# New timetables for all pairs, own ones for the first and the last, and set-up work in another order, in a normalisation, attention and feed-forward kernel

**Profile.** How to read it: one execution, slowest core, us unless ns; L and a number is a source line. 1 busy time by engine, 2 the same in 40 slices (tenths; PEclk the granted TensorE clock), 3 DMA queues, 4 the chain that set the end, 5 groups by cost and what they waited for, 6 DMA issues and landing times.

```text
span 1034.2 us, 29123 instructions
## 1 busy us (share of the span) xinstructions
PE 964.5 (93%) x10716; PEld 605.8 (59%) x10716; DVE 790.7 (76%) x1328; ACT 793.5 (77%) x2810; POOL 688.5 (67%) x683
## 2 busy tenths in 40 slices
PE   4799999999999999999999999999999999999876
PEld 2465565656656565655757566565665656565463
DVE  4776987778777887769878798778877788785942
ACT  3795878878688786987779786887868878698751
POOL 4845895469854795658946588556984579574650
PEclk9898999999999999999999999999999999999998
DMA  6000000000000000000000000000000000000000
GB/s 198 2 2 1 2 2 2 12 2 2 12 3 12 2 2 12 3 12 2 12 1 3 12 2 12 2 12 1 3 11 3 12 2 2 12 3 2 2 12 11
DMA packets 14935, 10.65 MB, mean 10 GB/s; under 512 B 3491, under 2 KB 14029, under 8 KB 14797
## 3 DMA queue, kind: packets, MB, share of 16 engines
q1 hardware_dynamic: 10572, 6.70, 2.2%
q10 hardware_dynamic: 4224, 2.10, 0.7%
HBM read 6.69 MB, written 2.10 MB: 9 GB/s over the span
## 4 chain that ended last, share of the span: by engine, by line
PE 49%; POOL 24%; ACT 11%; issue 9%; DVE 6%; DMA 0%; POOLq 0%; SPq 0%; DVEq 0%; ACTq 0%
PE ps L1093 8%; ACT PROB L605 8%; POOL AN L513 7%; POOL PROB L520 7%; POOL AN L494 7%; PE ps L1016 6%; PE ps L1067 5%; PE ps L973 5%; PE ps L1050 4%; PE ps L931 3%; PE ps L1100 2%; PE ps L964 2%; PE ps L937 2%; PE ps L1085 2%; PE ps L944 2%
## 5 line engine op out<-in xcount | busy, mean ns | idle before, releaser
L520 POOL TENSOR_TENSOR PROB<-PROB,RSUM 128x1024 f32<-128x1024 f32 x160 | 301.5, 1895 | 171.7 <-DVE RSUM L794 171.7
L605 ACT ACTIVATE PROB<-ps,NMAX 128x128 f32<-128x128 f32 (+1 forms) x1024 | 387.4, 428 | 36.5 <-DVE NMAX L781 30.9
L605 ACT ACTIVATION_READ_ACCUMULATOR PROB<-ps,NMAX 128x1 f32 x1024 | 246.7, 242 | 0.0
L781 DVE TENSOR_REDUCE NMAX<-ps 128x8 f32<-128x1024 f32 (+1 forms) x160 | 193.3, 1217 | 51.1 <-PE ps L973 34.4
L1016 PE MATMUL ps<-CONST,PROB 128*128 128x128 f32 x1280 | 188.2, 280 | 10.9 <-POOL PROB L520 5.8
L1016 PEld LDWEIGHTS ps<-CONST,PROB 128*128 128x128 f32 x1280 | 144.1, 142 | 70.8 <-issue 57.9
L494 POOL TENSOR_TENSOR AN<-AN,T 128x1024 f32<-128x1024 f32 x64 | 151.2, 2362 | 8.8 <-DVE AN L759 8.8
L931 PE MATMUL ps<-WQKV,H 128*128 128x512 f32 x256 | 125.7, 614 | 9.1 <-DVE PT L789 7.1
L612 ACT ACTIVATE PT<-ps 128x512 f32<-128x512 f32 x160 | 95.7, 603 | 47.5 <-PE ps L1016 45.2
L789 DVE COPY PT<-ps 128x512 f32<-128x512 f32 x160 | 108.0, 679 | 22.8 <-PE ps L1016 21.8
L513 POOL TENSOR_TENSOR AN<-AN,NN 128x1024 f32<-128x1024 f32 x64 | 121.7, 1902 | 4.4 <-POOL NN L508 0.4
(11 more groups left out here) (121 smaller groups left out, 1551.0 us busy)
## 6 DMA issues: line engine op xcount, KB each, us to landing
X<-in_L_attn_input SPq DMA_DIRECT2D x8, 256.0 KB, 2.8
out<-OUT ACTq DMA_DIRECT2D x8, 256.0 KB, 2.2
WQKV<-in_L_ffn_wqkv SPq DMA_DIRECT2D x2, 768.0 KB, 6.5
W<-in_L_ffn_w SPq DMA_DIRECT2D x2, 341.0 KB
KMA<-in_constants SPq DMA_DIRECT2D x1, 640.0 KB, 5.7
WO<-in_L_ffn_wo SPq DMA_DIRECT2D x2, 256.0 KB
CONST<-in_constants SPq DMA_DIRECT2D x1, 322.0 KB, 3.1
W<-in_L_ffn_w SPq DMA_DIRECT2D x4, 64.0 KB
```

The costliest lines, as they stand in the source:

```text
L520: pool.tensor_tensor(p, p, RSUM[:, r, 0:2 * heads, None].to_broadcast([P, 2 * heads, 1024 // (2 * heads)]), ALU.mult).then_inc(shares_read ...
L605: ins = act.activation(p, b[:, c], ACT.Exp, bias=NMAX[:, r % 4, one], accum_out=SUM[:, r % 4, one])
L781: dve.tensor_reduce(NMAX[:, double_slot(i, k) % 4, 0:2 * heads], b[:, :].rearrange("p (h k) -> p h k", h=2 * heads), AX_X, ALU.max, negate ...
```

**Timings so far.**

| what | value |
|---|---|
| median of 3 runs | 1038.85 us (1036.62 to 1040.3) |
| the profiled execution's own time | 1036.02 us |
| its span | 1034.2 us |
| busy: TensorE (PE) | 964.5 us, 93% |
| busy: ScalarE (ACT) | 793.5 us, 77% |
| busy: VectorE (DVE) | 790.7 us, 76% |
| busy: GpSimd (POOL) | 688.5 us, 67% |
| granted TensorE clock, share of full | 0.989 |
| load of the first pair's input | issued at 0.72 us; loads of this kind land 2.8 us later (median of 8) |

**Task.**

```python
xn = _layernorm(x, axis=-1)                 # x: (16, 256, 128), float32
x = x + attention(xn) + ffn(xn)

def attention(input):                       # 16 heads of 8, causal
    rx = _rotate(input, sin, cos)
    q = rx @ Wq.T
    k = rx @ Wk.T
    v = input @ Wv.T
    scores = jnp.where(causal, q @ k, -inf) / np.sqrt(8)
    return softmax(scores) @ v @ Wo.T + bo

def _layer(x, ...):                         # ffn(xn): two such layers, one behind the other
    h = shift_token(x)                      # half of the features from the token before
    q, k, v = jnp.split(h @ wqkv, 3, axis=-1)           # 8 heads of 64
    q = l2norm(q) * qs
    k = l2norm(k) * ksc
    q, k = rotary_xpos(q, k)
    o = local_attention(q, k, v)            # windows of 64, each sees itself and the one before
    x = x + o @ wo
    h = layernorm(shift_token(x)) * lg + lb
    a, g = jnp.split(h @ w1 + b1, 2, axis=-1)           # 2 x 341
    return x + (a * gelu(g)) @ w2 + b2
```

**Patch.** TIMES and PERIOD get new numbers, and two tables of the same form are added: FIRST places the steps of pair 0, LAST those of the last pair. A function picks the table; orders and PSUM banks follow from it. In the set-up, the first projection's weights (WQKV) are loaded ahead of attention's four weights. ScalarE and VectorE no longer wait for the memsets and for all first loads before their first step. The turning of attention's weights stands behind the first projection on TensorE, with a bank of its own (the last one) and the semaphore wat_ready for those who use WAT. On VectorE small constants, rotation tables and the copy to WAT stand behind the first normalisation. ScalarE writes the shifted input H0 ahead of XT, with a semaphore of its own, in every pair. The arithmetic of the steps is unchanged. The tables are cut here to the rows of some steps.

```diff
-PERIOD = 16451
...
+PERIOD = 16532
 TIMES = {
...
+    "proj_qk": (29216, 30295, 31727, 33601, 43560, 44246, 44796, 45392),
...
+    "sines": (29910, 30620, 33195, 34414, 44176, 44557, 45166, 45821),
...
+    "sums": (29721, 31813, 33540, 35820, 44047, 44635, 45143, 45731),
+    "add_sines": (31237, 33017, 35355, 36013, 44742, 45135, 45598, 46692),
+    "scale": (31713, 33345, 36680, 37143, 44824, 45321, 46213, 47071),
...
+    "wo": (40969, 50047),
...
+    "down": (43215, 53718),
...
+FIRST = {
...
-    "proj_qk": (5288, 6300, 7079, 9010, 19421, 19801, 20690, 21420),
...
-    "sines": (6256, 6443, 8087, 10376, 20061, 20640, 21258, 21772),
...
-    "sums": (5528, 7221, 8799, 10626, 19894, 20352, 21158, 21721),
-    "add_sines": (6862, 8254, 9285, 12002, 20380, 20871, 21340, 22422),
-    "scale": (7205, 9244, 10360, 12300, 20689, 21283, 21992, 22516),
...
-    "wo": (16357, 25139),
...
-    "down": (19064, 28642),
...
+    "turn_x": (10892,),
...
+    "turn_rx": (21551,),
...
+    "proj_qk": (19485, 21463, 27616, 31053, 43547, 43886, 44776, 45367),
...
+    "sines": (25585, 26827, 30520, 34592, 43930, 44572, 45384, 45881),
...
+    "sums": (19783, 27958, 28658, 33487, 43888, 44497, 45136, 45716),
+    "add_sines": (27483, 28787, 31374, 34907, 44433, 44855, 45414, 46408),
+    "scale": (28029, 31057, 34884, 35929, 44690, 45410, 46111, 46850),
...
+    "wo": (40816, 49942),
...
+    "down": (43200, 53743),
...
+LAST = {
...
+    "turn_x": (26709,),
...
+    "turn_rx": (29527,),
...
+    "proj_qk": (29203, 30335, 31917, 33652, 220264, 228726, 254566, 281645),
...
+    "sines": (29948, 30553, 33686, 34011, 234366, 254574, 272723, 299756),
...
+    "sums": (30228, 32072, 32810, 34204, 233835, 242201, 269737, 283883),
+    "add_sines": (31219, 33325, 35500, 35697, 248588, 274779, 300451, 339092),
+    "scale": (31794, 33914, 37339, 40485, 253510, 281133, 311550, 346383),
...
+    "wo": (143031, 410626),
...
+    "down": (208196, 457383),
...
+def stands(name, i, k, turns):
+
+    table = FIRST if i == 0 else LAST if i == turns - 1 else TIMES
+    return i * PERIOD + table[name][k]
+
+
 def steps_of(engine, turns):
 
-    steps = [(i * PERIOD + at, name, i, k) for name in ENGINE_STEPS[engine] for k, at in enumerate(TIMES[name])
+    steps = [(stands(name, i, k, turns), name, i, k) for name in ENGINE_STEPS[engine] for k in range(len(TIMES[name]))
              for i in range(turns)]
     return [step[1:] for step in sorted(steps)]
...
-def emptied_at(name, k):
+def emptied_at(name, i, k, turns):
 
     if name == "values":
-        return TIMES["evac_ob"][k - A_DOUBLES] if k >= A_DOUBLES else TIMES["evac_oa"][k // 2]
-    return max(TIMES[by][1 if by == "mask_k" else k] for by in EMPTIED_BY[name])
+        return stands("evac_ob", i, k - A_DOUBLES, turns) if k >= A_DOUBLES else stands("evac_oa", i, k // 2, turns)
+    return max(stands(by, i, 1 if by == "mask_k" else k, turns) for by in EMPTIED_BY[name])
 
...
         count, fills, free_from, last = [0] * BANKS, [0] * BANKS, [-10 ** 9] * BANKS, [None] * BANKS
+
+        free_from[BANKS - 1], last[BANKS - 1] = stands("q_a", 0, 0, turns), (BANKS, 1)
         for key in self.steps["tensor"]:
             name, i, k = key
             if name == "values" and not opens_output(k) or name not in EMPTIED_BY and name != "values":
                 continue
-            n = self.pair_of_banks(free_from) if name in DOUBLES else self.one_bank(free_from, i * PERIOD + TIMES[name][k])
+            n = self.pair_of_banks(free_from) if name in DOUBLES else self.one_bank(free_from, stands(name, i, k, turns))
             taken = range(n, n + (2 if name in DOUBLES else 1))
             after = sorted({last[m] for m in taken} - {None})
             count[n] += 1
             fills[n] += name != "values"
             self.turn[key] = (n, after, count[n], fills[n])
             for m in taken:
-                free_from[m], last[m] = i * PERIOD + emptied_at(name, k), (n, count[n])
+                free_from[m], last[m] = emptied_at(name, i, k, turns), (n, count[n])
 
...
-        emptied = [sem(f"emptied{n}") for n in range(BANKS)]
+        wat_ready = sem("wat_ready")
+        emptied = [sem(f"emptied{n}") for n in range(BANKS)] + [wat_ready]
...
+            sp.dma_start(WQKV[:, 0, :], wqkv[0]).then_inc(projection_loaded, 16)
             for n, w in enumerate((wq, wk, wv, wo_a)):
-                sp.dma_start(WA[:, n, :], w).then_inc(first_loaded, 16)
-            sp.dma_start(WQKV[:, 0, :], wqkv[0]).then_inc(projection_loaded, 16)
+                sp.dma_start(WA[:, n, :], w).then_inc(attention_loaded, 16)
             sp.dma_start(STAGE[:, 0:width - kept], consts[:, kept:width]).then_inc(tables_loaded, 16)
             for layer in range(DEPTH):
...
-            pool.wait_ge(first_loaded, ALL_FIRST)
+            pool.wait_ge(first_loaded, 16)
...
         @block.scalar
         def _(act):
-            act.wait_ge(constants_ready, 7)
             act.preload_act_table_set(EXP_TABLES)
-            act.wait_ge(first_loaded, ALL_FIRST)
-            for h in range(2):
-                act.activation(SQ[:, DB * h:DB * h + DB].rearrange("p (m j d) -> p m j d", m=2, d=DA),
-                               WA[:, 3, DB * h:DB * h + DB].rearrange("p (j m d) -> p m j d", m=2, d=DA),
-                               ACT.Copy).then_inc(wo_ordered, 1)
+
+            def order_wo():
+                act.wait_ge(attention_loaded, ALL_ATTENTION)
+                for h in range(2):
+                    act.activation(HIDT[:, 0, DB * h:DB * h + DB].rearrange("p (m j d) -> p m j d", m=2, d=DA),
+                                   WA[:, 3, DB * h:DB * h + DB].rearrange("p (j m d) -> p m j d", m=2, d=DA),
+                                   ACT.Copy).then_inc(wo_ordered, 1)
+
             tabled = [n for n, step in enumerate(plan.steps["scalar"]) if step[0] in ("gelu", "exps", "guess", "guess_x", "guess_h")]
...
                     act.activation(NV[:, 2, :], NV[:, 1, :], ACT.Exp, scale=-0.5).then_inc(rstd_guess, 1)
+                    if i == 0:
+                        act.wait_ge(constants_ready, 7)
...
-                    act.activation(XT[:, :], b[:, :], ACT.Copy)
                     bt = by_sequence(b[:, :])
                     act.activation(H0[0:64, i % 2, :, 0:T], bt[0:64], ACT.Copy)
-                    act.activation(H0[64:P, i % 2, :, 1:T + 1], bt[64:P], ACT.Copy).then_inc(empties("turn_x", i), 1)
+                    act.activation(H0[64:P, i % 2, :, 1:T + 1], bt[64:P], ACT.Copy).then_inc(shifted_ready, 1)
+                    act.activation(XT[:, :], b[:, :], ACT.Copy).then_inc(empties("turn_x", i), 1)
+                    if i == 0:
+                        order_wo()
...
         def _(dve):
-            dve.wait_ge(constants_ready, 7)
-
-            tabled = []
-
             def first_constants():
-                dve.wait_ge(first_loaded, ALL_FIRST)
+                dve.wait_ge(constants_ready, 7)
+                dve.wait_ge(first_loaded, 16)
                 dve.tensor_copy(IDENT_B[:, :], IDENT).then_inc(masks_ready, 1)
                 dve.tensor_scalar(CENTRE[:, :], IDENT, -1.0 / P, None, ALU.add).then_inc(masks_ready, 1)
+
+            def turned_weights():
                 dve.wait_ge(weights_turned, 1)
-                dve.tensor_copy(WAT[:, :, :], by_tile(two_banks[0][:, 0:512])).then_inc(wat_ready, 1)
+                dve.tensor_copy(WAT[:, :, :], by_tile(two_banks[3][:, 512:1024])).then_inc(wat_ready, 1)
...
             for name, i, k in plan.steps["vector"]:
-                if (name, i, k) == ("unit_x", 0, 0):
-                    first_constants()
-                elif (name, i, k) == ("mask_k", 0, 0) or (name, i, k) == ("sines", 0, 0):
-                    if not tabled:
-                        rotation_tables()
-                        tabled.append(name)
...
                     ins.then_inc(xn_ready, 1)
+                    if i == 0:
+                        first_constants()
+                        rotation_tables()
+                        turned_weights()
...
         @block.tensor
         def _(pe):
-            pe.wait_ge(first_loaded, ALL_FIRST)
-            for n in range(4):
-                if n == 3:
-                    pe.wait_ge(wo_ordered, 2)
-                ins = pe.transpose(two_banks[0][:, n * P:(n + 1) * P], SQ[:, 0:P] if n == 3 else WA[:, n, :], IDENT)
-            ins.then_inc(weights_turned, 1)
-            pe.wait_ge(wat_ready, 1)
+            pe.wait_ge(first_loaded, 16)
             pe.wait_ge(constants_ready, 7)
+
+            def turn_weights():
+                pe.wait_ge(attention_loaded, ALL_ATTENTION)
+                b = two_banks[3][:, 512:1024]
+                for n in range(4):
+                    if n == 3:
+                        pe.wait_ge(wo_ordered, 2)
+                    ins = pe.transpose(b[:, n * P:(n + 1) * P], HIDT[:, 0, 0:P] if n == 3 else WA[:, n, :], IDENT)
+                ins.then_inc(weights_turned, 1)
...
```

(224 more changed lines are left out.)

71 lines of the change are left out of this document (5 added, 66 removed).

**After the run.** About level: a run takes 0.44% less time than it did.

The changed kernel takes 1032.48 us (median of 6 runs, 1031.87 to 1034.68) beside 1036.93 us for the kernel before (6 runs): ratio 0.9956, 95% interval 0.994 to 0.9973. Compared once more, later, it took 1033.56 us beside 1035.17 us: ratio 0.9984, interval 0.997 to 0.9997. The change itself moved by 1.1 us between the two; the kernel before stood at 1036.93, 1039.51 and 1035.17 us in three sets of runs. The gain is thus 1.6 to 4.5 us, and part of the study is why it differs. The two profiled executions lie nearer to each other than the medians do: spans of 1034.2 and 1032.8 us.

The account below looks back on a forecast made before the run. The prediction took TensorE to bound the kernel away from its ends, and a chain through all engines to set the pace at the start. Sum: 1038.85 - 5 - 1 - 1 = about 1032 us, range 1021 to 1040.

Parts of the forecast that it names:

- The start: From kernel start to the first turn of the keys (28.16 us before): the new set-up brings it about 5 us earlier.
- statistics that follow the input's load: At the start: statistics follow the input's load and the WAT copy goes behind, 1.4 + 1.4 = 2.8 us.
- The rotation tables: At the start, holding VectorE from 18.77 to 21.28 us: these 2.5 us move into VectorE's wait for the projection.
- The middle: The stretch away from the kernel's two ends, bound by TensorE: the new order there counts 0.
- the 5.71 idle us in 200: TensorE's idle time between 200 and 400 us: that much to win back, as much room to lose.
- The way to a slower kernel that I had named: Steady order: TensorE waits 1.6 us more in each of eight pairs, 13 us, ending at 1045 us; slower 0.13.
- The first pair's own order: In the first pair: its own order gains 1 us more, an estimate.
- The last pair's own order: In the last pair: the new order holds the same GpSimd operations and is given 1 us.
- GpSimd's stretch in the second layer: In the last pair: GpSimd works almost in a row from 965.26 us until the last shares at 999.71 to 1001.65 us.

**Why the prediction was right in the time, and where its terms were off.**

**The main cause.** The kernel gets faster because of the set-up, not because of the timetables. With the new set-up and the old table for all pairs it took 1035.98 us beside 1039.51 us for the kernel before; with the new tables on the old set-up it took 1037.05 us beside 1035.17 us. The set-up is thus worth about 3.5 us in two separate sets of runs (the second on top of the new tables: 1037.05 against 1033.56 us), and the three tables together cost about 1.9 us (0.1 to 3.0 by the 95% interval of the ratio). For the whole change that makes -3.5 + 1.9 = -1.6 us, 1033.56 beside 1035.17 us; the first comparison had 1032.48 beside 1036.93 us. TensorE's idle time over the whole span points the same way with smaller sizes: 69.7 us before, 67.6 with the set-up alone, 70.2 with the tables alone, 68.2 and 68.6 in two traces of the change. So the set-up takes away 1.6 to 2.1 us of idle time and the tables add 0.5 to 1.0. The rest of the difference between the medians isn't idle time: between these traces TensorE's busy time moves from 962.3 to 969.2 us while the mean granted clock goes from 0.993 to 0.984. Which part of the new set-up gives how much was not run by itself.

**The start, predicted 5 us.** The mechanism was right in the main: statistics that follow the input's load and the copy of WAT behind the first projection bring the first transposes from 9.90 to 7.59 us, 2.3 us where 2.8 was forecast. The rotation tables were to vanish in VectorE's wait for the first projection; only about half of their 2.5 us did, since a load held them until 12.47 us and the projection ended at 13.81. The first turn of the keys came at 23.57 instead of 28.16 us, 4.6 us, of which the set-up alone gives 4.0 (24.18 us). What was mis-sized is how much of it reaches the end: 3.3 to 3.5 us in the two comparisons of kernels with and without the new set-up. In its trace the set-up alone takes only 2.3 us from TensorE's idle time in the first 60 us (21.7 to 19.4): with the old order the wait ahead of the first keys falls from 5.1 to 2.4 us, but waits of 2.0 us for a copy of VB and of 1.3 us for the rotated keys and queries come in.

**The middle, predicted 0.** This is the term that failed: the new order of the pairs in the middle was put at nothing. Each pair now takes 122.93 us where it took 122.5. With the old set-up and the new tables it is 122.95 us, with the new set-up and the old table 122.57, so the table does it. Over six pairs that made 737.10 instead of 735.06 us, 2.0 us. I had read the 5.71 idle us in 200 as room for either side and put nothing down; the change has 24.6 us of idle time in 700 us, before had 21.3. The waits of TensorE between 100 and 930 us (engine, line, waited for, total, times, longest) show what kind of loss it is, first before, then in the change:

```profile
PE ps L992 <- DVE PT L789: 6.1, 7, 0.9
PE ps L931 <- DVE PT L789: 6.1, 7, 0.9
PE ps L1016 <- DVE PT L789: 4.0, 7, 0.6
PE ps L964 <- ACT PT L612: 3.9, 7, 0.7
...
```

```profile
PE ps L1100 <- DVE PT L953: 6.2, 7, 1.0
PE ps L1187 <- ACT PROB L772: 4.4, 7, 0.8
PE ps L1100 <- DVE H L1027: 4.3, 6, 0.7
PE ps L1187 <- DVE PT L953: 2.6, 6, 0.4
PE ps L1187 <- POOL PROB L681: 2.6, 6, 0.5
...
```

No wait is long and each comes about once a pair: 25.0 us over eight rows before, 27.9 us over thirteen rows after. Some waits of the old order are gone; new in this stretch are above all waits for ScalarE's PROB (4.4 us in seven waits) and a projection's wait for its input H (4.3 us in six). Between 200 and 900 us the waits add up to 19.6 us before and 19.8 with the set-up alone, but to 22.9 in the change and 22.7 with the tables alone. A table of this kind isn't judged by a single wait, only by its period. The way to a slower kernel that I had named, a steady order that makes TensorE wait more, did occur, but with 0.3 to 0.4 us a pair and not the 1.6 that would have eaten the gain.

**The first pair's own order, predicted 1 us.** Its size depends on what it is set against. On the old set-up the new tables take 2.5 us from the idle time of the first 60 us (21.7 to 19.2), more than I gave. Against the new steady table it saves far more: with the first pair on that table the kernel took 1046.59 us beside 1039.51, slower than before. So the first pair's table mostly repairs what the new steady table would do to an empty machine.

**The last pair's own order, predicted 1 us.** From 900 us on the idle time is 21.2 us before, 19.8 in the change, 21.1 with the last pair on the steady table: 1.3 to 1.4 us less. As time it shows no gain over the kernel before: from the first transpose of the last pair to the end of the span it takes 198.6 us before and 199.4 in both traces of the change (201.6 with the last pair on the steady table). GpSimd's stretch in the second layer, which I held to be the limit, kept its length, as its operations are the same: it starts 1.6 us earlier and ends 1.7 us earlier.

**The sum.** I had -5 -1 -1 = -7 us from 1038.85 us. The misses of the terms (3.4 for 5 at the start, +2.0 for 0 in the middle) make the true change smaller than 7 us. The total of 1032 us came out by luck: the gain was 2.5 us smaller than forecast even in the comparison with the larger gain, and the kernel before stood 1.9 us lower there, at 1036.93 us. The time was right; the difference of 7 us was too large.

**What stays open.** The gain was 4.5 us in one comparison and 1.6 us in another, and the two 95% intervals only just overlap. The kernel before ran at a median granted clock of 0.986 in one set (1039.51 us) and 0.990 in another (1035.17 us), and 0.001 of clock goes with 0.66 us of time over the runs. Whether the first comparison fell into a set of low clock can't be told, since its runs of before, apart from the profiled execution (0.989), carry no clock. Whether the change earns its higher clock by its shorter waits at the start, or had it by chance, isn't shown: no two profiled executions, one of each kernel, have the same clock all along.

**What to carry to other kernels.**

Set-up work that isn't needed for the first long operation belongs behind it, as far as possible into waits that are there anyway: here the new set-up was worth 3.5 us of 1037, under either timetable. Judge a software pipeline's order by the distance from one pair to the next at the same instruction: 0.4 us more in each pair shows in the wait list only as the difference of many rows, but over six pairs of the trace gave back 2 of the 4.3 us that the start had won. An order that is good in the middle can be bad on an empty machine (some 10 us here), so a new steady order has to be tried with its own start.

**What the runs showed of the hardware.**

The granted clock at the start differs between these kernels along with the waits there. Windows of 20 to 30 us, before (with one inside its wait for the first keys) and in the change, then with the first pair on the steady table (20 to 45 us) and with the tables alone (20 to 25 us):

```profile
20.00:30.00 10.00, 4.89 (x17) 2.87 (x16) 9.12 (x19) 3.66 (x7) 7.05 (x8) 0.76 0.25 56
...
25.00:26.00 1.00, 0.00 (x0) 0.00 (x0) 1.00 (x2) 0.00 (x0) 1.00 (x1) 0.56 0.00 0
```

```profile
20.00:30.00 10.00, 8.69 (x60) 4.26 (x59) 9.80 (x12) 5.69 (x18) 9.15 (x10) 1.00 0.25 60
```

```profile
20.00:45.00 25.00, 13.85 (x74) 7.03 (x74) 15.20 (x20) 10.99 (x32) 16.62 (x17) 0.73 0.10 24
```

```profile
20.00:25.00 5.00, 3.86 (x6) 1.51 (x7) 4.96 (x11) 2.08 (x3) 2.40 (x4) 0.73 0.34 71
```

In the kernel before the clock fell from 2.4 to 1.2 GHz inside the 5.11 us wait for the first keys, which ended at 28.16 us; a mean of 0.76 over these 10 us is 4.8 us at the lower level, and more of it follows. The change has no wait of that length there (0.71 us ahead of its first keys) and keeps the full clock. With the first pair on the steady table, and waits of 3.52 and 4.38 us, 0.73 over 25 us is 13.5 us at the lower level; with the set-up alone a wait of 2.38 us went with a mean of 0.74 over 20 to 30 us. The length of one wait doesn't settle it: with the tables alone two waits of 1.00 and 1.11 us went with 0.73, while the change kept the full clock through one of 1.87 us at 18.33 us. The Trainium skill, "TensorE: Matmul & The Clock Gate", Part 1 on the HAM clock gate, says that the gate lets half of the pulses through unless the array has lately been busy; the trace of before agrees, with the fall inside its wait of 5.11 us. At a granted clock of 0.50 four matmuls of the projection take 3.73 us (at 35.78 us, first pair on the steady table), at full clock 1.88 us. The very first projection takes 3.78 us in the kernel before and in the change, though the clock column reads 1.00 there: for the first 10 to 20 us that column doesn't fit the durations, and the means over the first 60 us (0.94, 1.00, 0.86) leave that out. I had not expected that the same binary moves so far with the clock: the kernel before took 1035.58 us in a run at a mean clock of 0.992 and 1040.57 us in one at 0.984, on one chip and in one set.
